# Gated cross attention, one core: batch 0's first two row tiles of probabilities turned through DRAM, and the next batch's x W placed ahead of its attention

**Profiler page.** One profiled execution on the slowest core, in us unless ns is written; L12 is line 12 of the kernel. 1 busy time (PEld: TensorE's weight loads), 2 busy tenths in 40 slices (PEclk: granted clock), 3 DMA queues, 4 the chain that ended last, 5 costly groups with the idle time before them and its releaser, 6 DMA issues.

```text
span 171.1 us, 2119 instructions
## 1 busy us (share of the span) xinstructions
PE 164.5 (96%) x746; PEld 134.9 (79%) x746; DVE 97.2 (57%) x173; ACT 77.7 (45%) x163; POOL 70.6 (41%) x79
## 2 busy tenths in 40 slices
PE   7999999999999999999999999999999999999970
PEld 2688888888888888888888888888888888888960
DVE  0787475622369969111379969011389879035792
ACT  2688557823741378014741477015151573113641
POOL 1001902972950398603940498504000593003821
PEclk9999999999999999999999999999999999999997
DMA  3999887063316964390303855430003766520041
GB/s 93 315 380 430 330 249 290 0 245 123 124 48 249 214 228 163 99 326 30 123 0 71 215 206 203 139 152 0 0 0 99 175 220 242 164 86 0 6 184 61
DMA packets 12923, 26.88 MB, mean 157 GB/s; under 512 B 1264, under 2 KB 5104, under 8 KB 12528
## 3 DMA queue, kind: packets, MB, share of 16 engines
q1 hardware_dynamic: 12768, 26.61, 46.6%
q10 hardware_dynamic: 144, 0.13, 0.2%
HBM read 19.40 MB, written 7.34 MB: 156 GB/s over the span
## 4 chain that ended last, share of the span: by engine, by line
PE 96%; ACT 1%; issue 1%; DVE 0%; POOLq 0%; POOL 0%; ACTq 0%
PE work L536 16%; PE work L535 16%; PE work L534 16%; PE gate L536 13%; PE gate L535 13%; PE gate L534 13%; PE gate L702 3%; PE work L553 1%; PE work L563 1%; PE work L558 1%; PE gate L579 1%; PE gate L574 1%; PE gate L570 1%; PE work L629 1%; POOLq L65 0%
## 5 line engine op out<-in xcount | busy, mean ns | idle before, releaser
L323 POOL TENSOR_TENSOR rows<-v,rows 128x512 f32<-128x512 f32 x11 | 14.3, 1296 | 47.5 <-DVE v L799 47.4
L748 DVE TENSOR_TENSOR ct_lo<-work,ct_hi 128x512 fp32r<-128x512 f32 x8 | 5.5, 692 | 30.3 <-ACT ct_hi L461 30.3
L534 PE MATMUL gate<-wg_hi,xt_hi 128*128 128x512 f32 (+1 forms) x60 | 22.6, 377 | 0.0
L536 PE MATMUL gate<-wg_hi,xt_lo 128*128 128x512 f32 (+1 forms) x60 | 22.5, 375 | 0.0
L535 PE MATMUL gate<-wg_lo,xt_hi 128*128 128x512 f32 (+1 forms) x60 | 22.5, 375 | 0.0
L305 POOL TENSOR_TENSOR ctxt_lo<-ctxt_raw,ctxt_hi 128x512 fp32r<-128x512 f32 x8 | 13.9, 1754 | 16.3 <-ACT ctxt_hi L397 16.3
L461 ACT ACTIVATE ct_hi<-work 128x512 fp32r<-128x512 f32 x8 | 4.8, 598 | 33.1 <-PE work L536 33.1
L420 ACT ACTIVATE z<-z 128x512 f32<-128x512 f32 (+1 forms) x17 | 10.1, 601 | 19.7 <-DVE z L791 19.7
L305 POOL TENSOR_TENSOR ctx_lo<-ctx_raw,ctx_hi 128x512 fp32r<-128x512 f32 x8 | 10.1, 1288 | 20.5 <-ACT ctx_hi L406 20.5
L305 POOL TENSOR_TENSOR xt_lo<-xt_raw,xt_hi 128x512 fp32r<-128x512 f32 x12 | 15.2, 1299 | 7.5 <-ACT xt_hi L415 7.2
L444 ACT ACTIVATE prob<-work,neg_max 128x512 f32<-128x512 f32 x16 | 10.9, 688 | 12.7 <-DVE neg_max L775 12.7
(11 more groups left out here) (95 smaller groups left out, 398.4 us busy)
## 6 DMA issues: line engine op xcount, KB each, us to landing
rows<-x_dram SPq DMA_DIRECT2D x4, 1024.0 KB, 5.8
out_dram<-rows SPq DMA_DIRECT2D x15, 256.0 KB, 2.1
xt_raw<-x_t_dram SPq DMA_DIRECT2D x3, 1024.0 KB, 4.8
blocks<-raw_then_blocks SPq DMA_DIRECT2D x24, 128.0 KB, 2.3
raw_then_blocks<-blocks SPq DMA_DIRECT2D x6, 512.0 KB, 4.1
ctxt_raw<-ctx_t_dram SPq DMA_DIRECT2D x4, 512.0 KB, 4.5
ctx_raw<-ctx_dram SPq DMA_DIRECT2D x4, 512.0 KB, 5.8
xt_raw<-x_t_dram SPq DMA_DIRECT2D x4, 256.0 KB, 5.1
```

What stands on the lines that cost most here:

```text
L323: nc.gpsimd.tensor_tensor(rows[:, n, cols], v[:, n % 2, cols], rows[:, n, cols], ALU.add)\
L534: nc.tensor.matmul(bank, w_hi, m_hi, start=start, stop=False)
L536: return nc.tensor.matmul(bank, w_lo, m_hi, start=False, stop=stop)
L748: nc.vector.tensor_tensor(lo, whole, hi.bitcast(F32), ALU.subtract).then_inc(done, 1)
```

**Old kernel.**

- median of 3 runs: 173.34 us (173.12 to 173.54)
- the profiled execution's own time: 172.94 us
- its span in the trace: 171.1 us
- TensorE busy: 164.5 us, 96% of the span, 746 matmuls
- VectorE / ScalarE / GpSimd busy: 97.2 / 77.7 / 70.6 us
- chain that ended last: PE 96%, ACT 1%, issue 1%
- waits of TensorE for another engine in the whole trace: 1.2 us, once, before the first matmul
- mean granted clock: 0.994

**Computes.**

```python
memory_proj = jnp.einsum('bme,de->bmd', memory, W_mem)            # memory: (4, 512, 256)
scores = jnp.einsum('bnd,bmd->bnm', hidden_states, memory_proj) / jnp.sqrt(jnp.float32(D))
attn = jax.nn.softmax(scores, axis=-1)                            # x: (4, 512, 512), D = 512
memory_context = jnp.einsum('bnm,bmd->bnd', attn, memory_proj)
gate_input = jnp.concatenate([hidden_states, memory_context], axis=-1)
gate = jax.nn.sigmoid(jnp.einsum('bnf,df->bnd', gate_input, W_gate) + b_gate)
fused = hidden_states + gate * memory_context
return _rmsnorm(fused, norm_w)
```

**Change tried.** In batch 0 the tiles 0 and 1 are now turned by VectorE's block transposes and the way through DRAM, as in the later batches; only tiles 2 and 3 keep their TensorE transposes (8 in place of 16). TensorE's order around it becomes: gate_x of tile 2, gate_x of tile 3, the 8 transposes, x W of batch 1, attention of batch 0, scores of batch 1. The waits of x W on the parts of the next x are taken one 128-row part at a time in its first half. Batches 0 and 1 put tile n into bank work[n]; batches 2 and 3 keep the order before. The load of the next ctx moves ahead of the block stores in the DMA queue, and the loads of the bias, of batch 0's rows and of norm_w behind them. The first parts of ctxt and the weights on ScalarE, and the remainders of the weights on VectorE, move ahead of the parts of the probabilities; the attention's wait on the contexts of the batch before covers all four tiles.

```diff
--- before.py
+++ after.py
@@ -119,10 +119,9 @@
         gate = [stack.enter_context(nc.psum_tensor(f"gate{n}", [P, D], F32)) for n in range(TN)]
         work = [stack.enter_context(nc.psum_tensor(f"work{n}", [P, 512], F32)) for n in range(4)]
         xw_bank = [work[0], work[1]]
-        tile_bank = [work[2], work[3], work[0], work[1]]
+        tile_banks = [work, work] + [work[2:4] + work[0:2]] * (B - 2)
         ct_bank = [work[2], work[3]]
         wgm_bank = [gate[2], gate[3]]
-        context_bank = [work[2], work[3], work[0], work[1]]
         last_gate_bank = [gate[0], gate[1], gate[2], gate[3], gate[0]]
         last_context_bank = [work[0], work[1], work[2], work[3], work[1]]
 
@@ -228,18 +227,22 @@
                         sp.wait_ge(stored[i], 16 * b)
                 sp.dma_start(rows[:, :, :], x[b].rearrange("(t p) d -> p t d", p=P)).then_inc(x_loaded, 16)
 
+            def trips(b, h):
+                return b if h == 0 else b - 1
+
             def store_blocks(b, h):
-                sp.wait_ge(flip_done, TN * (b - 1) + PAIR * (h + 1))
-                if b > 1:
-                    sp.wait_ge(moved_loaded[h], 16 * (b - 1))
+                sp.wait_ge(flip_done, PAIR if b == 0 else TN * b - PAIR + PAIR * (h + 1))
+                if trips(b, h) > 0:
+                    sp.wait_ge(moved_loaded[h], 16 * trips(b, h))
                 for q in range(QN):
                     sp.dma_start(blocks[h, :, :, q, :].rearrange("c j r -> j c r"),
                                  flipped[q * Q:(q + 1) * Q, h].rearrange("j c t s i -> j c (t s i)"))\
                         .then_inc(blocks_stored[h], 16)
 
             def load_moved(b, h):
-                sp.wait_ge(blocks_stored[h], 16 * QN * b)
-                sp.wait_ge(pt_ready, TN * b)
+                sp.wait_ge(blocks_stored[h], 16 * QN * (trips(b, h) + 1))
+                if b > 0:
+                    sp.wait_ge(pt_ready, TN * b)
                 sp.dma_start(moved[:, h].rearrange("p q t s i -> p (q t s i)"),
                              blocks[h].rearrange("c j q r -> (c j) (q r)")).then_inc(moved_loaded[h], 16)
 
@@ -255,10 +258,12 @@
             load_xt(1)
             sp.dma_start(wmt_raw[:, :, :], w_mem_t).then_inc(wmt_loaded, 16)
             load_ctxt(1)
+            load_ctx(1)
+            store_blocks(0, 0)
+            load_moved(0, 0)
             sp.dma_start(bias[:, :], b_gate.partition_broadcast(P)).then_inc(bias_loaded, 16)
             load_rows(0)
             sp.dma_start(normw[:, :], norm_w.partition_broadcast(P)).then_inc(normw_loaded, 16)
-            load_ctx(1)
             load_xt(2)
             load_ctxt(2)
 
@@ -441,17 +446,17 @@
 
             def exponentials(b, n):
                 act.wait_ge(max_done, TN * b + n + 1)
-                nc.scalar.activation(prob[:, n, :], tile_bank[n][:, :], ACT.Exp, bias=neg_max[:, n:n + 1],
+                nc.scalar.activation(prob[:, n, :], tile_banks[b][n][:, :], ACT.Exp, bias=neg_max[:, n:n + 1],
                                      accum_out=row_sum[:, n:n + 1]).then_inc(exp_done, 1)
 
             def pt_first_part_from_bank(n):
-                act.wait_ge(pt_done, n + 1)
+                act.wait_ge(pt_done, n - PAIR + 1)
                 nc.scalar.activation(pt_hi[:, :, n * P:(n + 1) * P],
-                                     tile_bank[n][:, :].rearrange("p (m j) -> p m j", j=P), ACT.Copy)\
+                                     tile_banks[0][n][:, :].rearrange("p (m j) -> p m j", j=P), ACT.Copy)\
                     .then_inc(pt_hi_done, 1)
 
             def pt_first_part(b, n):
-                act.wait_ge(moved_loaded[n // PAIR], 16 * b)
+                act.wait_ge(moved_loaded[n // PAIR], 16 * (b + 1 if n < PAIR else b))
                 nc.scalar.activation(in_tile_order(pt_hi, n), moved[:, n // PAIR, :, n % PAIR], ACT.Copy)\
                     .then_inc(pt_hi_done, 1)
 
@@ -491,21 +496,27 @@
                 exponentials(0, n)
             wgm_first_part(1)
             xt_first_parts(1, range(KD))
-            for n in range(TN):
-                pt_first_part_from_bank(n)
+            ctxt_first_parts(1)
             act.wait_ge(wmt_loaded, 16)
             for e in range(KE):
                 nc.scalar.activation(wmt_hi[:, e, :], wmt_raw[:, e, :], ACT.Copy, scale=0.5)\
                     .then_inc(wmt_hi_done, 1)
-            ctxt_first_parts(1)
+            for n in range(PAIR, TN):
+                pt_first_part_from_bank(n)
+            for n in range(PAIR):
+                pt_first_part(0, n)
+            for e in range(KE):
+                xw_first_part(1, e)
 
             for b in range(B - 1):
                 c_first_parts(b)
                 ctx_first_parts(b + 1)
-                xw_first_part(b + 1, 0)
+                if b > 0:
+                    xw_first_part(b + 1, 0)
                 if b + 2 < B:
                     xt_first_parts(b + 2, range(3))
-                xw_first_part(b + 1, 1)
+                if b > 0:
+                    xw_first_part(b + 1, 1)
                 if b + 2 < B:
                     xt_first_parts(b + 2, range(3, KD))
                 for n in range(TN):
@@ -580,11 +591,14 @@
                                          start=False, stop=False)
 
             def xw(b):
-                pe.wait_ge(xt_ready, KD * (b + 1))
-                if b > 1:
+                if b == 1:
+                    pe.wait_ge(exp_done, 2)
+                else:
                     pe.wait_ge(v_done, TN * (b - 1))
                 for e in range(KE):
                     for k in range(KD):
+                        if e == 0:
+                            pe.wait_ge(xt_ready, KD * b + k + 1)
                         last = xw_part(b, e, k)
                     last.then_inc(xw_done, 1)
 
@@ -602,14 +616,15 @@
 
             def scores(b, n, e):
                 ns = slice(n * P, (n + 1) * P)
+                bank = tile_banks[b][n]
                 if n == 0:
                     pe.wait_ge(xw_ready, KE * b + e + 1)
                     pe.wait_ge(ctxt_ready, KE * b + e + 1)
-                if n < 2 and e == 0 and b > 0:
-                    pe.wait_ge(ct_ready, KE * (b - 1) + n + 1)
-                if n == TN - 1 and e == 0:
+                if bank in ct_bank and e == 0 and b > 0:
+                    pe.wait_ge(ct_ready, KE * (b - 1) + ct_bank.index(bank) + 1)
+                if bank is xw_bank[1] and e == 0:
                     pe.wait_ge(xw_ready, KE * (b + 1))
-                last = product(tile_bank[n][:, :], xw_hi[:, e, ns], xw_lo[:, e, ns],
+                last = product(bank[:, :], xw_hi[:, e, ns], xw_lo[:, e, ns],
                                ctxt_hi[:, e, :], ctxt_lo[:, e, :], e == 0, e == KE - 1)
                 if e == KE - 1:
                     last.then_inc(scores_done, 1)
@@ -626,12 +641,12 @@
                 pe.wait_ge(prob_ready, TN * b + n + 1)
                 for m in range(KM):
                     ms = slice(m * P, (m + 1) * P)
-                    last = nc.tensor.transpose(tile_bank[n][:, ms], prob[:, n, ms], ident[:, :])
+                    last = nc.tensor.transpose(tile_banks[b][n][:, ms], prob[:, n, ms], ident[:, :])
                 last.then_inc(pt_done, 1)
 
             def attend_ctx(b):
                 if b > 0:
-                    pe.wait_ge(v_done, TN * (b - 1) + 2)
+                    pe.wait_ge(v_done, TN * b)
                 pe.wait_ge(ctx_ready, KM * (b + 1))
                 pe.wait_ge(pt_ready, TN * (b + 1))
                 for e in range(KE):
@@ -667,7 +682,7 @@
                     pe.wait_ge(wmt_ready, e + 1)
                 if e == 0:
                     pe.wait_ge(exp_done, TN * (b + 1) + n + 1)
-                last = product(context_bank[n][:, :], ct_hi[:, e, ns], ct_lo[:, e, ns],
+                last = product(tile_banks[b + 1][n][:, :], ct_hi[:, e, ns], ct_lo[:, e, ns],
                                wmt_hi[:, e, :], wmt_lo[:, e, :], e == 0, e == KE - 1)
                 if e == KE - 1:
                     last.then_inc(context_done, 1)
@@ -705,14 +720,16 @@
             all_scores(0)
             gate_weights(1)
             gate_x(0, 2)
+            gate_x(0, 3)
             pe.wait_ge(ident_done, 1)
-            for n in range(TN):
+            for n in range(PAIR, TN):
                 transposes(0, n)
-            gate_x(0, 3)
+            xw(1)
             attend_ctx(0)
 
             for b in range(B - 1):
-                xw(b + 1)
+                if b > 0:
+                    xw(b + 1)
                 all_scores(b + 1)
                 for n in range(2):
                     for e in range(KE):
@@ -772,7 +789,7 @@
 
             def row_max(b, n):
                 dve.wait_ge(scores_done, TN * b + n + 1)
-                nc.vector.tensor_reduce(neg_max[:, n:n + 1], tile_bank[n][:, :], AX.X, ALU.max, negate=True)\
+                nc.vector.tensor_reduce(neg_max[:, n:n + 1], tile_banks[b][n][:, :], AX.X, ALU.max, negate=True)\
```

(28 more changed lines are left out.)

**Predicted.** TensorE, working back to back from its first matmul, was taken to bound the kernel; removing half the transposes gave 173.34 - 0.83 = 172.5 us, between 172.2 and 173.0, with the trip through DRAM hidden.

**After the run.** The edit hardly moved the run time (-0.36%).

The changed kernel takes 172.71 us, median of 7 runs (172.50 to 172.84), beside 173.27 us for the kernel before, also 7 runs (173.12 to 173.54). The medians lie 0.56 us apart. The ratio of the runs is 0.9964, with a 95% interval of 0.9953 to 0.9975: 0.36% faster, which is 0.62 us (0.43 to 0.81). The profiled execution took 172.8 us itself, its span is 171.0 us, and its mean granted clock 0.993.

The account below looks back on a forecast made before the run.

Parts of the forecast that it names:

- the way through DRAM: Batch 0's turned rows: ready near 37.4 us, attention able to begin near 39.1 us, about 1.7 us of slack.
- the 8 transposes: Batch 0 on TensorE: half of the 16 transposes' 1.66 us goes, 0.83 us off TensorE's chain.
- The mis-sized term: Kernel's end: each matmul taken away shortens it unless a new wait eats it; full 0.83 us subtracted from 173.34 us.
- the later batches to be untouched: Later batches: TensorE waited for nothing, and the changed bank waits end microseconds earlier than they are asked for.
- The DMA steps: Batch 0: second flip done near 27.5 us, four stores land near 31.5, the 4.1 us load lands near 35.6.
- The strongest rival: Before batch 0's attention: block load lands past 40 us, wait about 3 us, kernel 175.5 us; slower overall given 0.06.
- The other edges: Before x W and tile 3's gate: next x's low parts by 33.9 us, gate weights' remainder about 29.5 against 30.1.

**Why the prediction was right in direction and mechanism, and its gain 0.2 to 0.3 us too large.**

**The gain is the 8 transposes.** The prediction said that TensorE works back to back, so that half of the 1.66 us of transposes, 0.83 us, comes off the end. This is shown. With only those 8 transposes left out of the kernel before, the stretch from the gate weights of batch 0 to the scores of batch 1 shrinks by 0.91 us and the kernel takes 172.58 us, ratio 0.9959. With each of the 8 remaining transposes done twice in the changed kernel, that stretch is 20.81 us again, the kernel takes 173.62 us, ratio 1.0024, and all of the gain is gone. In the changed kernel itself that stretch is 19.97 us in place of 20.84.

**The mis-sized term: the end was taken to follow TensorE in full.** The forecast was 172.5 us from 173.34, a gain of 0.83 us; measured were 172.71 beside 173.27, which is 0.56 us, or 0.62 by the ratio of 0.9964. The prediction held the later batches to be untouched, as TensorE waits for nothing there. TensorE doesn't, but in the last batch VectorE starts its first gated context (the product of gate and context, the first such operation of the batch) 0.36 us late, and the chain behind it (VectorE, ScalarE, GpSimd's row factors, VectorE again) ends 0.26 us later against TensorE's last context: 3.55 us in place of 3.29. 0.87 - 0.26 = 0.61 us, which agrees with what was measured. The cause is the place of that instruction in VectorE's stream. The kernel before, with four idle memsets added at VectorE's start so that the instruction stands at the same place, shows the same late start and the same 3.55 us, and takes 173.56 us, ratio 1.0013 (1.0004 to 1.0022). The changed kernel with two such memsets doesn't show it, has 3.28 us, and takes 172.46 us, ratio 0.9956 (0.9941 to 0.9971). These times overlap with those of the kernels without memsets, so it is the traces that show the 0.26 us: each of five with the instruction at that place, and none of the other four. Nothing in a profile of the kernel before announces this.

**The start is no part of the change.** In the pair of traces the changed kernel reaches the second half of the gate weights 0.49 us later (25.15 against 24.66). But in profiles of the kernel before with the 8 transposes left out, with two memsets and with four memsets, none of which touches TensorE's work up to there, it is reached at 25.11, 25.16 and 25.07 us. The profiled execution of the kernel before waited less for its first inputs (its TensorE reaches at 11.22 us the work that the changed kernel's reaches at 11.68), and at 172.94 us it was also quicker than its median of 173.27. Two spans of single executions, 171.1 and 171.0 us, would have hidden most of the gain.

**The way through DRAM was hidden, as forecast, but with half the slack.** The prediction had the turned rows ready near 37.4 us and the attention at 39.1. They were ready at 38.86, the attention began at 39.67: 0.8 us of slack, not 1.7. The DMA steps were sized well (second flip done at 28.0 for 27.5, load in by 35.0 for 35.6). The miss is VectorE: from the load to the last turned low part the prediction had 1.8 us, and nothing for the weights' low parts that VectorE does ahead of it; it took 3.9. Two low parts of the weights took 3.02 us and two of the turned probabilities 2.38 us, while GpSimd's subtractions ran beside them; such a pair takes 1.3 us in the kernel before. In the same trace two low parts read from PSUM took 1.27 us with GpSimd busy as well. Moving the weights' parts to a time when GpSimd is idle brought them to 1.28 us and the slack to 1.7 us, and the time did not fall (172.86 us): the attention never waited. The delay can fall on GpSimd instead: near 105 us of the changed kernel's trace the two turned low parts take 1.28 us, and the pair of GpSimd's subtractions beside them 4.15 us, where such a pair takes 2.5 us elsewhere in that trace. The Trainium skill, in "SBUF — State Buffer", section "SBUF: two separate sides", says that VectorE and GpSimd share a pair of ports which one instruction holds to its end, on VectorE's side also for operations with two SBUF inputs, against GpSimd operations that read SBUF. By that rule the two-input operations on SBUF wait for GpSimd and the one that reads PSUM doesn't, and this trace agrees (1.2 to 1.5 us beside 0.64 each).

**The strongest rival was named rightly and priced too low.** It was that the load of the blocks lands past 40 us behind 1.5 MB of other loads, so that the attention waits 3 us and the kernel takes 175.5 us. It did not come: the load was in by 35.0 us. What such a wait costs is shown by another run. With x W put back behind the attention, TensorE waited 4.64 us, the granted clock then was 0.50, and the kernel took 180.36 us, 7.2 us more than before: the clock added 2.9 us to the wait. The prediction counted such a wait at its length alone. The Trainium skill, in "TensorE: Matmul & The Clock Gate", section "What's actually happening", has the throttled state as the default which activity releases; the 0.50 behind the idle time, and the 0.89 of the 4 us in which the attention ends and x W begins, agree with it.

**The other edges held.** The prediction let the low parts of the next x be ready one by one ahead of x W, and the low part of the gate weights ahead of tile 3's gate. In the changed kernel GpSimd ends the fourth part at 34.8 us, when x W wants it at 36.3, and the gate weights' part is done at 29.7 us, when the gate wants it at 30.6. TensorE waited for neither, nor for a bank in the later batches.

**What to carry to other kernels.**

Where TensorE has no gap, a transpose moved to another engine and through DRAM can be worth its full length on TensorE (0.87 us here for 0.83), but only if independent matmuls stand between the request and the use: here 5.4 us of x W hid the trip, and without them the change would have cost 7 us. Size VectorE's share of such a trip with GpSimd's work beside it, and with what stands ahead of it in VectorE's program, and price a wait of TensorE with the clock it loses. A gain of half a per cent is read from stretches of equal work in both traces, not from two spans: both ends of the kernel moved here by 0.3 to 0.5 us for reasons outside the edit's purpose.

**What the runs showed of the hardware.**

One VectorE instruction, the first gated context of the last batch, started 0.36 us late depending only on how many instructions stood ahead of it. Its place is counted in VectorE's program, with one more for each second condition of a wait. At places 186, 188 and 192 it was not late, at 190 it was, in the kernel before (with four memsets) and in the changed one. An instruction queue of the DMA moves with it. Its one packet in this region, in a window of 2 us of the changed kernel from 155.5 us on:

```profile
DMA packets 1, 0.01 MB, mean 4 GB/s; under 512 B 0, under 2 KB 0, under 8 KB 0
...
q14 instruction: 1, 0.01, 1.7%
```

It falls 0.63 us behind the start of the late instruction, in the changed kernel (156.55 us) and in the kernel before with four memsets (157.35 us); with two memsets in the changed kernel it came at about 140 us. Since it moves when only VectorE's stream is lengthened, it belongs to VectorE's instruction loading. That the loading is what holds the instruction up is the likeliest reading, but no run shows it directly. The Trainium skill, in "Runtime: NRT & Kernel Launch", section "Instruction fetch mechanics", states that an engine's instructions are refilled in blocks of 16 KiB, and that crossing a boundary is mostly hidden; if the late start is such a crossing, it cost 0.36 us at one place and nothing visible at the others, and this queue's packets are of some 8 KB (5 packets, 0.04 MB in the page of before).
